# Two layers on eight cores: expert results gathered back by row, and the second attention's preparation chunk by chunk in the same program

## The chip, the cores and the metric

The kernel runs on all eight cores of one Trainium2 chip, cores 0 to 3 on one die and 4 to 7 on the other. Each core runs the same program; they exchange nothing. The metric is the device time of the slowest core in microseconds. A core has TensorE (matrix products, with a granted clock of 1.2 or 2.4 GHz), VectorE, ScalarE, GpSimd (POOL) and the queue engine SyncE (SP), each with its own in-order stream of instructions; they wait for each other through semaphores. DMAs are issued from SP (plain ones) and from POOL (those whose rows are given by an index in memory).

## What is computed

Two transformer layers on 2048 rows of 128 numbers, with a norm behind each sublayer. Cut to what matters here:

```python
x = norm(x + windowed_attention(x))            # layer 0, 16 heads of 8, window of 128 to each side
probs = softmax(x @ w_router); topk_w, topk_idx = top_k(probs, 2)       # 8 experts, 2 per row
h = gelu(einsum('te,ieh->tih', x, w1) + b1); out = einsum('tih,ihe->tie', h, w2) + b2
x = norm(x + sum over the two experts of weight * out)
scores = q k^T / 8, causal, 16 heads of 64                              # layer 1
x = norm(x + softmax(scores) v @ wo)
x = norm(x + routed experts (4 of 32) + shared expert)
```

Layer 0 is computed in full by every core. From the second attention on, a core computes only its own 256 rows: 16 of each tile of 128 rows. Keys and values need all 2048 rows, so the whole normed x is needed before the last of the attention, and its first 512 rows before the first.

## The kernel before

A tile is 128 rows; there are T = 16 tiles, in NC = 4 chunks of TB = 4. The program is a sequence of blocks, and all engines meet at the end of each block.

**First experts** (`layer0_experts`, from line 869). A router gives every row two experts. The 4096 pairs (row, expert) are sorted by expert into TILES0 = 39 tiles of 128 slots, each of one expert, with some slots empty. One-hot products (lines 1231 and 1009) turn slots into signed row numbers; `source` (which row a slot reads, line 1240) and `target` (to which row of `z_rows` it writes, empty slots to spare rows, lines 1278 to 1284) come from them. The loop over the 39 tiles then does, per tile: an indirect DMA on POOL that gathers 128 rows of x (line 950), a transpose, the first product, gelu, transposes, the second product, `result` (line 1267, VectorE, into one of four `out` buffers), and an indirect DMA on POOL that scatters the 128 results to `z_rows` by row and choice (line 962). When all 39 have landed, SP loads `z_rows` in eight plain DMAs, two per chunk (line 937). Per chunk, VectorE adds both results with their gates to x and takes the statistics (lines 1309 to 1320), ScalarE takes the root (1148), VectorE the reciprocal and bias, ScalarE the normed x (1151), TensorE transposes it (972) and ScalarE copies the transposed chunk (1088). Chunks follow each other in a pipeline. The loop's last step on TensorE (line 1449) is the product of the query and key weights, `wqk`, one 128x128 matrix per head.

**Second attention** (`layer1_attention`, from line 1485), a block of its own. First the core's own rows are picked out of all tiles (line 1578), turned (1583), and copied as high and low halves (`own_hi`, `own_lo`, each fp32 number as a sum of two reduced ones, so that a product is three matmuls, `product`, lines 864 to 866). `x_hi`, `x_lo`, `rows_hi`, `rows_lo` are the halves of all x, transposed and not. Then `qk` (lines 1593 to 1598): for each of 16 heads, `wqk` times the own rows, 256 columns at a time, two heads per PSUM bank, eight banks; ScalarE and VectorE take the halves `qk_hi` and `qk_lo` (1699, 1736). The own 256 rows times 16 heads are 4096 columns, in CHUNKS1 = 8 turns of 512 columns; turn order is ORDER1. Because attention is causal, turn m needs 2m + 2 key tiles: 72 units of (turn, key tile) in all.

`layer1_steps` (line 1356) writes the order of the units out by hand, the same for all engines. For each turn there are maxima first: 80 products of 128 queries with up to 512 keys (`rows`, line 1610) of which VectorE takes the maximum (1748), then a `peak` (1753) that collects them and a `shift` (1622, 1758) that puts the negated maxima into row 0 of `qk_hi`. Then per unit: `scores` (three matmuls), two exponentials on ScalarE (1711, 1712), their difference `p_lo` on POOL (1570), and, three units behind, `sums`. At the end of a turn come `denominator` and `mix`. Before the first unit stand the four maxima, the peak and the shift of the first turn; all other maxima are paced between the units, looking up to SHIFTS1 - 1 turns ahead:

```python
given = needed[0]
steps += maxima[:given] + [("shift", 0)]
...
        soon = range(turn + 1, min(turn + SHIFTS1, CHUNKS1))
```

SP loads the weights of the last experts (two DMAs of 3.3 MB, line 1476) when the own rows have been turned.

Of the kernel before, what the change touches and what calls it, by code (L numbers as in the profile page):

```python
# [7 lines left out]

# [81 lines left out]
class Chip:  # L90


    def __init__(self, nc, io, ctx):
# [9 lines left out]
        self.y_own, self.x_own = self.y[:, 0:TQ, :], self.y[:, TQ:2 * TQ, :]  # L103
        self.xT_own = self.y[:, 2 * TQ:3 * TQ, :].rearrange("p t e -> p (t e)")
# [53 lines left out]
PIECES0 = 4  # L158
HOT = 9
GATES_AT = 3  # L160
WK_AT = (9, 11, 13, 15)
SOURCE, OWNER, TARGET = 1, 2, 3
ROW_DMAS0 = 16 * K0
PAD_ROW, PAD_ROWS = K0 * S, 4
# [6 lines left out]
ROUTE_PAD = ROUTE_EXPERT + 1  # L171
ROUTE_COLS = ROUTE_PAD + COLS0


def route_constants():
# [6 lines left out]
    for k in range(K0):  # L182
        c[:, ROUTE_ID + k * T:ROUTE_ID + (k + 1) * T] = (1 - 2 * k) * (row[:, None] + P * np.arange(T)[None, :] + 1)
    c[:, ROUTE_EXPERT] = row % LOWER
    c[:, ROUTE_PAD:ROUTE_COLS] = PAD_ROW + np.arange(COLS0)[None, :] % PAD_ROWS * P + row[:, None]
# [3 lines left out]
class Experts0Weights:  # L189
# [5 lines left out]
    def __init__(self, chip):  # L195
        nc = chip.nc
        sb = lambda name, shape: chip.ctx.enter_context(nc.sbuf_tensor("f0_" + name, shape, F32))
        self.route, self.bias, self.router = sb("route", [P, ROUTE_PAD]), sb("bias", [P, F0 + E]), sb("w_router", [P, N0])
# [14 lines left out]
    def small(self, sp):  # L213
        io = self.chip.io
        sp.dma_start(self.route[:, :], io["route0"][:, :ROUTE_PAD]).then_inc(self.s_small, 16)
# [653 lines left out]
def layer0_experts(chip, experts, weights):  # L869

    nc, io, ps = chip.nc, chip.io, chip.ps
    with ExitStack() as ctx:
# [3 lines left out]
        NG, NXB, NOB = 6, 3, 4  # L876
        w1_hi, w1_lo, w2, marks, rows = experts.w1_hi, experts.w1_lo, experts.w2, experts.marks, experts.rows
# [6 lines left out]
        chosen, total, rec, gates = sb("chosen", [P, T, K0]), sb("total", [P, T]), sb("rec", [P, T]), sb("gates", [P, T, K0])  # L884
# [9 lines left out]
        signed, token, away, pad, pad_rows, target = (sb("signed", [P, COLS0]), sb("token", [P, COLS0]), sb("away", [P, COLS0]), sb("pad", [P, COLS0]),  # L894
                                                       sb("pad_rows", [P, COLS0]), sb("target", [P, COLS0], U32))
        n_bias = sb("n_bias", [P, T])
# [7 lines left out]
        z_rows = nc.dram_tensor("z_rows", (PAD_ROW + NOB * P, E), F32, kind="Internal").ap()  # L904
# [12 lines left out]
        HALF_PIECES = PIECES0 // 2  # L917
        PER = PAIRS0 // PIECES0
        EARLY = T // 2
        POOLED = 2  # L920

        with nc.Block() as block:
            @block.sync
# [1106 lines left out]
```

## Time and profile before

| | |
|---|---|
| time, median of 3 runs | 737.99 us (737.91 to 738.01) |
| the profiled execution | 733.5 us, span 731.3 us on the slowest core (core 3), spans of the others 722.9 to 730.4 us |
| TensorE busy | 594.5 us, 81% of the span, 3488 matmuls |
| VectorE busy | 433.3 us, 59% |
| ScalarE busy | 381.9 us, 52% |
| POOL busy | 287.6 us, 39% |
| DMA | 29.23 MB, 40 GB/s on the mean |

How to read the rows further on. Times are in us from the start of the span. A line of the timeline has: start, duration, engine, line of the kernel, operation, what it writes and reads with sizes, the number of merged instructions, and in square brackets the idle time before with what ended it. PE is TensorE, DVE is VectorE, ACT is ScalarE, SPq the queue engine. A row of busy times has: stretch, its length, then busy us and number of instructions for TensorE, its weight loads, VectorE, ScalarE and POOL, then the granted clock of TensorE (1.00 is 2.4 GHz, 0.50 is 1.2 GHz), the share of time in which the 16 DMA engines worked, and GB/s. A row of instructions of one line has: engine, operation, count, shortest, median and longest duration in ns, first and last start, shapes. A row of the page's groups has: busy us, mean ns of one, then the idle time before them with what ended most of it. Matmuls are pipelined and their ends modelled, so the distance from one to the next says more than their duration.

### The profile page before, as it was taken

What the parts mean: (1) busy time and instruction counts of PE and PEld (TensorE: products, weight loads), DVE (VectorE), ACT (ScalarE), POOL (GpSimd) and SP (SyncE); (2) the same over time, 40 slices, a digit from 0 to 9 for tenths busy, and PEclk for the clock granted to TensorE, in tenths of its full rate; (3) what the DMA queues carried; (4) which work ended last, traced back from release to release, by engine and by line L of the source; (5) the groups of instructions that cost most, each with busy time, mean ns of one, the idle gap of its engine ahead of it and who ended that gap; (6) DMA issues with size and microseconds to landing.
All of it is one profiled execution on the core that took longest, in us unless ns stands there. A gap on an engine that the chain in (4) does not pass through costs nothing. (4 is left out here: it accounts for less than half of the span.)

```text
span 731.3 us, 11189 instructions; the slowest of 8 cores (722.9 to 731.3 us)
## 1 busy us (share of the span) xinstructions
PE 594.5 (81%) x3488; PEld 432.0 (59%) x3488; DVE 433.3 (59%) x1288; ACT 381.9 (52%) x831; POOL 287.6 (39%) x325
## 2 busy tenths in 40 slices
PE   4695999999999987615987888926689899999796
PEld 1463656656566654514876776815456676677585
DVE  5069766966889963586453343466678764522334
ACT  2644478657856568572433343337334455574642
POOL 6000222322334348204564555400144576684351
PEclk9869899999999999756999899955798999999898
DMA  3202000200020340321111112142900000000000
GB/s 100 57 2 57 1 1 1 60 1 2 1 58 2 112 145 1 103 72 26 37 45 34 37 40 36 35 115 67 336 1 1 1 0 1 0 1 2 0 1 8
DMA packets 20075, 29.23 MB, mean 40 GB/s; under 512 B 2386, under 2 KB 14164, under 8 KB 19252
## 3 DMA queue, kind: packets, MB, share of 16 engines
q1 hardware_dynamic: 17524, 23.41, 11.2%
q0 software_dynamic: 2496, 5.12, 2.8%
q8 instruction: 31, 0.51, 0.3%
q14 instruction: 24, 0.20, 0.1%
HBM read 20.59 MB, written 3.74 MB: 33 GB/s over the span
## 5 line engine op out<-in xcount | busy, mean ns | idle before, releaser
L659 DVE CUSTOM_DVE_ANT_0 ps<-ps,const 128x384 f32<-128x384 f32 (+1 forms) x256 | 133.7, 565 | 32.0 <-PE ps L500 31.2
L608 ACT ACTIVATE a_probs<-ps 128x384 f32<-128x384 f32 (+1 forms) x256 | 110.2, 484 | 67.3 <-PE ps L518 66.4
L1570 POOL TENSOR_TENSOR a_p_lo<-a_probs,a_p_hi 128x512 fp32r<-128x512 f32 x72 | 88.7, 1236 | 73.0 <-ACT a_probs L1712 71.7
L518 PE MATMUL ps<-a_q_st,a_k_own 128*128 128x384 f32 (+1 forms) x256 | 93.2, 385 | 5.1 <-DVE a_row_max L659 5.0
L500 PE MATMUL ps<-a_k_own,a_q_st 128*128 128x384 f32 (+1 forms) x256 | 88.6, 368 | 9.7 <-DMA a_k_own<-a_k_st 4.9
L439 POOL TENSOR_SCALAR_AFFINE_SELECT a_probs<-a_probs 128x512 f32<-128x512 f32 x60 | 40.1, 669 | 128.1 <-ACT a_probs L608 128.1
L1711 ACT ACTIVATE a_p_hi<-ps 128x512 fp32r<-128x512 f32 x72 | 41.4, 574 | 75.4 <-PE ps L866 51.2
L518 PEld LDWEIGHTS ps<-a_q_st,a_k_own 128*128 128x128 f32 x256 | 47.6, 191 | 38.5 <-ACT a_probs L608 25.8
L443 POOL TENSOR_SCALAR_AFFINE_SELECT a_probs<-a_probs 128x512 f32<-128x512 f32 x60 | 38.7, 644 | 70.2 <-ACT a_probs L608 70.2
L1748 DVE TENSOR_REDUCE a_row_max<-ps 128x1 f32<-128x512 f32 (+3 forms) x80 | 47.9, 607 | 28.8 <-PE ps L1610 17.4
L500 PEld LDWEIGHTS ps<-a_k_own,a_q_st 128*128 128x128 f32 x256 | 48.8, 195 | 23.5 <-ACT a_vT L578 7.6
L1257 DVE TENSOR_TENSOR f_hT_lo<-ps,f_hT_hi 128x512 fp32r<-128x512 f32 x39 | 26.9, 691 | 57.7 <-ACT f_hT_hi L1133 43.0
L1127 ACT ACTIVATE f_hid<-ps 128x512 f32<-128x512 f32 x39 | 23.4, 599 | 72.3 <-PE ps L1028 41.1
L962 POOL DMA_INDIRECT z_rows<-f_out,f_target x39 | 38.6, 989 | 54.8 <-DVE f_out L1267 48.4
L534 PE MATMUL ps<-a_probs,a_v_pv 128*32 128x256 f32 (+2 forms) x704 | 53.0, 397 | 6.1 <-POOL a_probs L443 3.3
L950 POOL DMA_INDIRECT f_x_in<-x_rows,f_source x39 | 38.7, 991 | 37.0 <-DVE f_owner L1243 26.8
L1712 ACT ACTIVATE a_probs<-ps 128x512 f32<-128x512 f32 x72 | 41.0, 569 | 0.0
L1610 PE MATMUL ps<-a_x_hi,a_qk_hi 128*128 128x512 f32 (+3 forms) x80 | 32.8, 421 | 7.7 <-DVE a_row_max L1748 5.1
L659 DVE DVE_READ_ACCUMULATOR2_ANT a_row_max<- 128x1 f32 x256 | 36.3, 142 | 0.0
L1046 PE MATMUL ps<-f_w,f_hT_hi 128*128 x156 | 29.3, 312 | 6.9 <-ACT f_hT_hi L1133 6.9
L1773 DVE RECIPROCAL a_rec<-ps 128x512 f32<-128x512 f32 x8 | 26.9, 3358 | 7.3 <-PE ps L1660 7.3
L1650 PE MATMUL ps<-a_p_hi,a_rows_hi 128*128 128x512 f32 x72 | 30.2, 419 | 0.0
(307 smaller groups left out, 1375.7 us busy)
## 6 DMA issues: line engine op xcount, KB each, us to landing
f_w<-in_ffn SPq DMA_DIRECT2D x2, 3328.0 KB, 22.0
a_k_own<-a_k_st SPq DMA_DIRECT2D x16, 256.0 KB, 4.3
f_raw<-in_w SPq DMA_DIRECT2D x2, 2048.0 KB, 12.5
f_rows<-z_rows SPq DMA_DIRECT2D x8, 256.0 KB, 5.7
x<-in_x SPq DMA_DIRECT2D x4, 256.0 KB, 6.4
x_rows<-x SPq DMA_DIRECT2D x2, 512.0 KB, 3.9
f_x_in<-x_rows,f_source POOLq DMA_INDIRECT x39
z_rows<-f_out,f_target POOLq DMA_INDIRECT x39
```

Source lines behind the costliest of these rows:

```text
L439: nc.gpsimd.affine_select(out=pr[:, :, 0:P], in_=pr[:, :, 0:P], compare_op=ALU.is_gt, fill=0.0, base=0, pattern=[[0, G0], [1, P]], channel ...
L443: nc.gpsimd.affine_select(out=pr[:, :, 2 * P:], in_=pr[:, :, 2 * P:], compare_op=ALU.is_ge, fill=0.0, base=0, pattern=[[0, G0], [-1, P]], ...
L500: nc.tensor.matmul(bank[:, 0:(hi_t - lo + 1) * P], q_st[:, g % QB0, t * P:(t + 1) * P], k_own[:, b, a, lo * P:(hi_t + 1) * P], start=True, ...
L518: nc.tensor.matmul(ps[:, score_bank(u), (lo - kb + 1) * P:(hi_t - kb + 2) * P], k_own[:, b, a, kb * P:(kb + 1) * P], q_st[:, g % QB0, lo * ...
L534: last = nc.tensor.matmul(ps[quadrant(a), OUT_BANK + o % 2, u % TB * P:(v % TB + 1) * P], v_pv[:, b, kb, a, :], probs[:, (g * T + kb) % PB ...
L608: nc.scalar.activation(probs[:, (g * T + kb) % PB0, a, cols], ps[:, score_bank(u), cols], ACT.Exp, scale=SCALE0).then_inc(s_exp, 1)
L659: nc.vector.tensor_tensor_reduce(out=sc, in0=sc, in1=chip.const[:, CONST_MASK + (lo - t + 1) * P:CONST_MASK + (hi_t - t + 2) * P], scale=1 ...
L950: nc.gpsimd.indirect_dma_start(out=x_in[:, n % NG, :], out_offset=None, in_=x_rows[:, :], in_offset=bass.IndirectOffsetOnAxis(ap=source[:, ...
L1570: nc.gpsimd.tensor_tensor(p_lo[:, u % NLOW, lo:], probs[:, u % NRAW, lo:], p_hi[:, u % NPB, lo:].bitcast(F32), ALU.subtract).then_inc(s_p_ ...
L1711: nc.scalar.activation(p_hi[:, u % NPB, lo:], ps[:, SCORE_BANK + u % SCORE_BANKS, lo:], ACT.Exp, scale=SCALE1)
L1712: nc.scalar.activation(probs[:, u % NRAW, lo:], ps[:, SCORE_BANK + u % SCORE_BANKS, lo:], ACT.Exp, scale=SCALE1).then_inc(s_exp, 1)
L1748: nc.vector.reduce_max(row_max[:, t * HALVES1 + half, piece:piece + 1], ps[:, n % ROW_BANKS, 0:width], AX.X).then_inc(s_max, 1)
```

## The change

1. **Slots instead of signed ids.** A pair now remembers its slot (`target` = `slot`, a cast). Each of the 39 result tiles is stored as it is to 128 consecutive rows of `z_rows`, by a plain DMA on SP's queue; signs, spare rows and the six VectorE operations for them go. The results come back by 32 indirect DMAs on POOL, one for each tile and choice, each of 128 rows picked by `target`.
2. **One program.** `layer0_experts` no longer opens a block but returns its five engine programs, and `layer1_attention` runs them first in its own block. Each engine but TensorE, which waits for the results alone, then waits in `handed.over` for all 39 results and their stores.
3. **Chunk by chunk.** The fuse, norm, picking, turning, halving and `qk` of the second attention are steps of `layer1_steps`, run for one chunk after the other: `fuse`, `root`, `centre`, `pick`, `turn`, `norm`, then two `qk` groups, each 8 heads times 64 columns (24 matmuls), through the shared bank `SIDE_BANK` after the first chunk. `own` follows the last.
4. **Eight maxima ahead.** The maxima, peaks and shifts of the first two turns, 8 of the 80 maxima, stand between the steps of the second chunk. The pacing of the others looks at all later turns.
5. **Buffers and loads.** `p_lo` has 3 buffers instead of 4; `den` and `rec` have one instead of two; the subtraction for `wv` (`values`) moves to unit 16. One half of the last experts' weights is loaded when the stores are done, the other when the fuses are.

The diff, cut to its core:

```diff
+        def sync(sp):
...
+            weights.sync(sp)
+            for n in range(TILES0):
+                sp.wait_ge(s_out, n + 1)
+                sp.dma_start(z_rows[n * P:(n + 1) * P, :], out[:, n % NOB, :]).then_inc(s_out_dma[n % NOB], 16)
...
-                pool.wait_ge(s_found, TARGET)
-                for n in range(TILES0):
-                    if n + NG < TILES0:
-                        gather(n + NG)
-                    pool.wait_ge(s_out, n + 1)
-                    nc.gpsimd.indirect_dma_start(out=z_rows[:, :], out_offset=bass.IndirectOffsetOnAxis(ap=target[:, n:n + 1], axis=0),
-                                                 in_=out[:, n % NOB, :], in_offset=None).then_inc(s_out_dma[n % NOB], 16)
+            for n in range(NG, TILES0):
+                gather(n)
...
+    def over(self, engine):
+
+        engine.wait_ge(self.s_out, TILES0)
+        self.stored(engine)
...
+    steps = [(what, 0) for what in ("fuse", "root", "centre", "pick", "turn", "norm")]
+    given, shifts, divided = 0, 0, 0
+    for c in range(NC):
+        following = [(what, c + 1) for what in ("root", "centre", "pick", "turn", "norm")] if c + 1 < NC else []
+        steps += [("qk", 2 * c)] + ([("fuse", c + 1)] if following else []) + [("qk", 2 * c + 1)] + following[:1]
+        limit = needed[2 * c + 1] if 2 * c + 1 < ROWS_BEFORE else given
+        share = -(-(limit - given) // 4)
+        for step in following[1:]:
+            steps.append(step)
+            steps += maxima[given:min(given + share, limit)]
+            given = min(given + share, limit)
+            while ("peak", shifts) in steps and shifts < ROWS_BEFORE:
+                steps.append(("shift", shifts))
+                shifts += 1
+    steps.append(("own", 0))
...
-        soon = range(turn + 1, min(turn + SHIFTS1, CHUNKS1))
+        soon = range(turn + 1, CHUNKS1)
...
-        NPB, NLOW, NRAW = 5, 4, 2
+        NPB, NLOW, NRAW = 5, 3, 2
...
+        PICK_BANK, TURN_BANK, NORM_BANK = ([bank] + [SIDE_BANK] * (NC - 1) for bank in (1, 2, 0))
+        QK_BANK = [3, 1] + [SIDE_BANK] * (2 * NC - 2)
...
+                before.sync(sp)
+                handed.over(sp)
+                later.load_units(sp, 1)
+                sp.wait_ge(s_fused, 2 * T)
+                later.sync(sp)
+                later.load_units(sp, 0)
...
+                def back(t, k):
+                    nc.gpsimd.indirect_dma_start(out=rows[:, k, t, :], out_offset=None, in_=handed.z_rows[:, :],
+                                                 in_offset=bass.IndirectOffsetOnAxis(ap=handed.target[:, k * T + t:k * T + t + 1], axis=0)
+                                                 ).then_inc(s_back[t // TB], 16)
+
+                handed.over(pool)
+                for t in range(T):
+                    for k in range(K0):
+                        back(t, k)
...
+                    elif what == "qk":
+
+                        if n == 0:
+                            pe.wait_ge(s_wlo, H1 // TB)
+                        if n % 2 == 0:
+                            pe.wait_ge(s_own_lo, n // 2 + 1)
+                            if n:
+                                pe.wait_ge(s_xlo, n + 1)
+                        elif n > 1:
+                            pe.wait_ge(s_lo, n)
+                        else:
+                            pe.wait_ge(s_own_sb, 1)
+                        mine = own_of(n // 2)
+                        for j, h in enumerate(range(H1)[heads_of(n)]):
+                            last = product(nc, ps[:, QK_BANK[n], j * OWN_COLS:(j + 1) * OWN_COLS], wqk_hi[:, h, :], wqk_lo[:, h, :], own_hi[:, mine], own_lo[:, mine])
+                        last.then_inc(s_qk, 1)
...
+                    if what == "fuse":
+                        dve.wait_ge(s_back[n], 16 * K0 * TB)
```

## Rows read from the trace of the kernel before

**Rows 1.** Busy time by stretch, core 3; columns explained above.

```profile
472.00:500.00 28.00, 9.79 (x60) 6.01 (x64) 14.61 (x75) 10.46 (x24) 1.30 (x3) 0.61 0.31 80
500.00:521.00 21.00, 14.29 (x95) 11.15 (x88) 15.97 (x28) 12.91 (x25) 0.12 (x1) 0.66 0.62 202
521.00:560.00 39.00, 34.60 (x148) 23.87 (x149) 27.76 (x43) 14.23 (x29) 16.82 (x14) 0.85 0.22 81
```

**Rows 2.** Timeline at the end of the first expert loop, columns explained above.

```profile
471.45 0.42 DVE L1267 TENSOR_REDUCE f_out<-ps 128x128 f32<-128x256 f32 x1 [0.57 <-PE ps L1050]
472.39 0.97 POOL L962 DMA_INDIRECT z_rows<-f_out,f_target  x1 [0.27 <-issue]
475.58 6.65 SPq L937 DMA_DIRECT2D f_rows<-z_rows  x8
480.47 1.14 DVE L1309 SCALAR_TENSOR_TENSOR y<-f_rows,f_gates,x 128x128 f32<-128x128 f32 x4 [8.59 <-DMA f_rows<-z_rows]
```

**Rows 3.** Timeline, the first maximum and the first scores of the units.

```profile
515.42 0.59 PE L1610 MATMUL ps<-a_x_hi,a_qk_hi 128*128 128x384 f32 x1 [2.56 <-DVE a_qk_lo L1736]
520.80 0.80 PE L864 MATMUL ps<-a_qk_hi,a_x_hi 128*128 128x512 f32 x1 [0.77 <-DVE a_qk_hi L1758]
```

**Rows 4.** Timeline, gathers on POOL at the start of the loop.

```profile
331.05 1.20 POOL L950 DMA_INDIRECT f_x_in<-x_rows,f_source  x1 [26.78 <-DVE f_owner L1243]
333.85 0.45 PE L1016 MATMUL ps<-const,f_x_in 128*128 128x128 f32 x1 [4.44 <-DMA f_x_in<-x_rows,f_source]
335.37 0.97 POOL L950 DMA_INDIRECT f_x_in<-x_rows,f_source  x1 [0.27 <-issue]
```

**Rows 5.** Instructions of line 1267 on core 4, columns explained above.

```profile
L1267 DVE TENSOR_REDUCE f_out<-ps x39: 411/415/425, 345.6 to 447.9; 128x128 f32<-128x256 f32 x39
```

**Rows 6.** DMA issues: queue, count, KB each, median us to landing.

```profile
f_w<-in_ffn SPq DMA_DIRECT2D x2, 3328.0 KB, 22.0
...
out<-y SPq DMA_DIRECT2D x1, 128.0 KB, 1.8
```

**Rows 7.** Timeline, first chunk of the norm after the experts.

```profile
483.35 0.37 DVE L1320 BATCH_NORM_AGGREGATE ln_mv<-ln_stats 128x2 f32<-128x6 f32 x4
483.75 0.30 ACT L1148 ACTIVATE ln_std<-ln_mv,eps 128x4 f32<-128x4 f32 x1 [12.63 <-DVE ln_mv L1320]
484.49 1.65 ACT L1151 ACTIVATE x<-y,f_n_bias,ln_rstd 128x128 f32<-128x128 f32 x4 [0.45 <-DVE f_n_bias L1324]
```

**Rows 8.** Timeline, own rows picked and turned, low halves of x.

```profile
499.49 1.93 PE L1578 MATMUL ps<-x,const 128*32 128x128 f32 x32 [1.12 <-PEq L922]
502.13 1.11 PE L1583 MATMUL ps<-const,y 128*128 128x128 f32 x4 [0.71 <-ACT y L1684]
505.33 2.49 DVE L1733 TENSOR_TENSOR a_x_lo<-xT,a_x_hi 128x512 fp32r<-128x512 f32 x4
```

**Rows 9.** Timeline, small matmuls, and the two halves of one qk bank.

```profile
327.52 0.72 PE L1009 MATMUL ps<-f_ids,f_marks 128*128 128x40 f16 x16 [0.68 <-DVE f_marks L1231]
471.93 2.82 PE L1449 MATMUL ps<-a_wk,a_wq 64*128 64x128 f32 x32 [0.52 <-DVE f_out L1267]
507.15 0.60 ACT L1699 ACTIVATE a_qk_hi<-ps 128x512 fp32r<-128x512 f32 x1 [0.23 <-PE ps L866]
507.79 0.69 DVE L1736 TENSOR_TENSOR a_qk_lo<-ps,a_qk_hi 128x512 fp32r<-128x512 f32 x1
```

**Rows 10.** The page's costliest groups, the maxima; columns explained above.

```profile
L1748 DVE TENSOR_REDUCE a_row_max<-ps 128x1 f32<-128x512 f32 (+3 forms) x80 | 47.9, 607 | 28.8 <-PE ps L1610 17.4
```

**Rows 11.** Waits of core 3: who waited for whom, us, times, longest.

```profile
ACT f_hid L1127 <- remote: 20.0, 6, 3.9
```

**Rows 12.** Span and mean granted TensorE clock of a core.

```profile
core 4: 730.4 us, clock 0.856
```

**Rows 13.** Busy time of core 4 over its units, columns as in rows 1.

```profile
500.00:658.00 158.00, 148.96 (x595) 109.78 (x593) 84.25 (x113) 74.78 (x144) 91.28 (x74) 0.81 0.04 14
```

**Rows 14.** Instructions of line 1711 on core 3, columns as in rows 5.

```profile
L1711 ACT ACTIVATE a_p_hi<-ps x72: 383/598/602, 522.5 to 664.3; 128x512 fp32r<-128x512 f32 x64, 128x256 fp32r<-128x256 f32 x8
```

More of the change, by code:

```diff
@@ L1353, in last_unit @@
     return UNIT_OF[turn, (ORDER1[turn] + 1) * CHUNK_TILES - 1]
+ROWS_BEFORE = 2
 def layer1_steps():
-    steps = []
-    first_unit = [UNIT_OF[turn, 0] for turn in range(CHUNKS1)]
     maxima = []
@@ L1363, in layer1_steps @@
     needed = [maxima.index(("peak", turn)) + 1 for turn in range(CHUNKS1)]
-    given = needed[0]
-    steps += maxima[:given] + [("shift", 0)]
-    shifts, divided = 1, 0
+    first_unit = [UNIT_OF[turn, 0] for turn in range(CHUNKS1)]
+    steps = [(what, 0) for what in ("fuse", "root", "centre", "pick", "turn", "norm")]
[13 more added lines that the diff above has]
+    steps.append(("own", 0))
     for u, (turn, kt) in enumerate(UNITS1):
+        while shifts <= turn:
+            steps.append(("shift", shifts))
+            shifts += 1
         steps.append(("scores", u))
@@ L1482, in gpsimd, with layer1_attention @@
             self.chip.nc.gpsimd.tensor_copy(self.owner[:, self.load(n), :], self.units[:, self.load(n), E1_OWNER:E1_DOWN]).then_inc(self.s_owners, 1)
-def layer1_attention(chip, weights, later, own):
+def layer1_attention(chip, weights, later, own, handed, before):
     nc, io, ps = chip.nc, chip.io, chip.ps
@@ L1575, in _ @@
             def _(pe):
-                for t in range(T):
-                    quadrant = slice(t % TB * Q0, (t % TB + 1) * Q0)
-                    last = nc.tensor.matmul(ps[quadrant, 0, t // TB * P:(t // TB + 1) * P], chip.const[:, CONST_SELECT:CONST_SELECT + Q0], chip.x[:, t, :],
-                                            start=True, stop=True, skip_group_check=True)
-                last.then_inc(s_own, 1)
-                pe.wait_ge(s_own_sb, 1)
-                for b in range(T // TB):
-                    last = nc.tensor.transpose(ps[:, 1, tile(b)], spread[:, b, :], chip.ident)
@@ L1659, in _ @@
                             pe.wait_ge(s_rec, n)
-                        nc.tensor.matmul(ps[:, DEN_BANK, :], ones[0:1, :], den[:, n % 2, :], start=True, stop=True).then_inc(s_den, 1)
+                        nc.tensor.matmul(ps[:, DEN_BANK, :], ones[0:1, :], den[:, :], start=True, stop=True).then_inc(s_den, 1)
                 pe.wait_ge(s_wv, 1)
@@ L1682, in _ @@
             def _(act):
[L1683 to L1684 removed]
+                before.scalar(act)
+                handed.over(act)
                 for n in range(H1 // TB):
@@ L1721, in _ @@
             def _(dve):
+                before.vector(dve)
+                handed.over(dve)
                 nc.vector.tensor_copy(ident_bf[:, :], chip.ident).then_inc(s_const, 1)
```

999 lines of the change are left out of this document (509 added, 490 removed).

## The prediction, made before the changed kernel was run

> **What bounds the kernel now.** I read the busy times by stage first, then the timeline of the seam between the first expert loop and the attention units, since the diff leaves the loop and the unit stage almost alone. The profiled execution took 733.5 us for a span of 731.3 us, 4.5 us under the 737.99 us median of the runs shown, so my sum is made against 733.5 and 4.5 is added at the end. In the stage table [rows 1] TensorE is busy for 34.6 of 39 us once the attention units run, but only 9.8 of 28 us between the last expert tile and 500 us, and VectorE 14.6: that seam is a chain of short dependent steps, in which no engine is full. It begins when the last expert result is reduced (471.45 + 0.42 = 471.87, call it T0), passes the scatter on POOL, its landing and the loads on SP's queue (475.58) and the first fused tile at 480.47 [rows 2], and ends with the first scores at 520.80 [rows 3]. So the seam costs 520.80 - 471.87 = 48.9 us. Whatever the change does there is on the path of the end: nothing else runs beside it.
>
> **The change part by part, in order of time.**
>
> Slots instead of signed ids: six small VectorE steps and one DMA go, one cast comes. Before the loop this takes two steps of about 0.2 us off the path and four more that stand ahead of the w2 halves; I put -1.2 us, bounds 0 and -1.5.
>
> The loop: the 39 scatters leave POOL's queue for SP's, behind the four weight loads. A gather on POOL takes 0.97 us plus 0.27 us before the next [rows 4], a scatter the same [rows 2], so POOL had 2.48 us of work per tile. On core 4 the loop of 39 tiles took 447.9 - 345.6 = 102.3 us [rows 5], 2.69 a tile, longer than POOL needs and with ScalarE and TensorE handing over without it. I take 0; bounds -3, for gathers that had stood behind a scatter, and 0, since a store of 2 us is short against the 7.5 us after which its buffer is wanted again.
>
> End of the loop, T0 to the start of the gathers back: all four engines now wait for 39 results and their stores. The only row of a plain store is the kernel's output, 128 KB in 1.8 us [rows 6]; with its issue 2.1 us, so 474.0.
>
> The gathers back: 32 indirect DMAs on POOL, one by one, at 0.97 + 0.27 = 1.24 us [rows 4]: 39.7 us, where eight plain loads needed 4.9 us to the first use (475.58 to 480.47) [rows 2]. From issue to use takes 333.85 - 331.05 = 2.8 us [rows 4], so the eight of a chunk are usable 7 x 1.24 + 2.8 = 11.5 us after 474.0, at 485.5, and the next chunks at 495.5, 505.4 and 515.3. While VectorE worked on SBUF the first of these instructions took 1.20 us instead of 0.97; at that price the four dates slip by up to 2, 4, 6 and 8 us. The Trainium skill, page "SBUF — State Buffer", section "SBUF: two separate sides", says that a gather's descriptors wait while a VectorE copy in its fast mode holds that port; only three such casts stand here, ahead of the first fuse, so by it the dates would slip by less than 1 us and the sum stay. Half of the second expert weights now load beside the first gathers, 3.3 MB; two such loads landed in 22 us (median of both) [rows 6]. I add 0 to chunk 0 and keep up to 5 us for the range.
>
> One chunk through the prologue. Each step waits for the one before, and banks and `spread` are single. Per chunk: fuse, sixteen overlapping instructions from 480.47 to 483.35 + 0.37 = 483.72, 3.25 [rows 2, 7]; root to centre 484.49 - 483.75 = 0.74; four centres 1.65 [rows 7]; pick, four of the sixteen that took 1.93, 0.75 with the start [rows 8]; copy 0.33, turn 0.45, two small copies 0.55, all three estimates from the 0.30 of a small ScalarE instruction [rows 7] and a quarter of the four transposes; four transposes 1.11 + 0.1 = 1.2 [rows 8]; x_hi 0.65 (as the 0.60 copy of 512 columns) [rows 9]; x_lo 0.72 (2.49 for four plus the start) [rows 8]. Then two `qk` groups. Before, 48 matmuls of 256 columns made all of qk; now it is 8 groups of 24 matmuls with only 64 columns each, 192 in all, and every one needs its own load of 128 weight columns. No row has this shape. Bounds per matmul: 0.045 us (16-bit weights, 16 in 0.72) and 0.088 us (fp32 weights, 128 columns, 32 in 2.82) at the high clock, and twice that at 1.2 GHz [rows 9]; so 1.1 to 2.1, or 2.2 to 4.2 us a group. I take 3.0: the granted clock of this seam was 0.61 and 0.66 on the mean [rows 1], so mostly the low level, 1.2 GHz, and the new bursts are no longer than the gaps between them. The Trainium skill, page "TensorE: Matmul & The Clock Gate", section "LDWEIGHTS (loading the stationary operand)", gives 128/1.2 = 107 ns for such a weight load, an estimate of 2.6 us a group; by it the sum would be 3 us less.
>
> A group then goes through ScalarE (0.65) and VectorE (0.72) before its partner may write the shared bank, and VectorE runs the next chunk's fuse between the two halves. A chunk's period from one first qk to the next is therefore 3.0 + 1.37 (first group), 3.0 + 0.65 (second; it covers the 3.25 of the fuse), 0.72, root to x_lo 0.74 + 1.68 + 0.75 + 0.33 + 0.45 + 0.55 + 1.2 + 0.65 + 0.72 = 7.07: together 15.8 us. That is more than the 9.9 us in which eight gathers are issued, so from chunk 1 on the gathers are hidden and the chain is what is late next.
>
> Sum. Chunk 0 lands 485.5; fuse to transposes 8.4: 493.9; qk 0 and its two halves 4.4: 498.3; fuse 1, half of qk 1, root and centre 3.25 + 0.72 + 0.74 + 1.68: 504.7; then pick to x_lo with the eight maxima, two peaks and two shifts threaded in, 4.7 + 4.6 = 9.3 (before, four maxima and a shift took 520.80 - 515.42 = 5.4 by themselves, so some 10 us of work, which I take as half hidden in ScalarE's steps) [rows 3]: 514.0. Two periods of 15.8: 545.6. qk 6 and 7, 4.4 each, and the `own` step 1.25: 555.6. First scores then start 34.8 us later than the 520.80 of before. The granted clock may rise inside some bursts: -3.
>
> The units: four small maxima, a peak and a shift less in the first four units, where VectorE is busy 27.8 of 39 us [rows 1]; mean 0.607 us a maximum [rows 10], these narrow ones less: -2.4. `p_lo` has three buffers instead of four; with sums three units behind, the wait that this adds is met when the exponentials are done, 0. `den` and `rec` get single, in an order that VectorE keeps anyway, 0. `values` (1.2 us) only moves. If the third buffer did bind, it could cost some 0.1 us a unit, 7 us over 72. The last weights are issued at about 541 and are first wanted at unit 30: hidden.
>
> Net: +34.8 - 3 - 1.2 - 2.4 = +28.2 us; 733.5 + 28.2 = 761.7, and 4.5 more is 766.
>
> **The rivals.**
>
> *Gather-bound prologue.* If a 64-column group costs the 1.1 us bound and the clock is high, the period is about 12.3 us and chunk 0 ends early; the maxima fit into waits. First scores at about 540, +19; with -1.2, -2.4 and -3 in the loop, 750. The extreme of it, every chunk hidden under POOL, is 515.3 + 3.25 + 7.07 + 2 x 2.5 + 1.1 = 532, +11, or 742. For it: 192 matmuls are little work. Against: the clock of [rows 1] and one bank.
>
> *Late gathers and dear groups.* 4.2 us a group, chunk 0 5 us late from the weight load: eight groups add 9.6, so +43 instead of +28: 781. For it: DMA busy 0.62 in the stage that loads these weights now [rows 1]. Against: gathers are small.
>
> *Faster, through the loop.* Core 3 waits 20.0 us in six waits of ScalarE that end with an outside event [rows 11]; core 4 shows no such wait, and has its last result at 447.9 against 471.45 [rows 2, 5]. If scatters on POOL cause that, cores of the first die gain 20 us, with nothing for core 4, which ends at 730.4 by a granted clock of 0.81 in its units [rows 12, 13]. The kernel gets faster only if that clock lifts too (its 158 us of units against 664.3 - 522.5 = 141.8 and some 4 of ends on core 3 [rows 13, 14], so -12) and the prologue stays under about +12, the gather-bound extreme: 738 - 12 - 3.6 + 11 = 733. It decides from a prologue below +16. Small chance.
>
> *The overlap isn't there.* The programs are one, but each engine runs in order and waits for the whole loop (`over`), so nothing starts before T0; that is already in my sum and not a further case.
>
> **How the numbers follow.** Chain-bound, 752 to 776: 0.65. Gather-bound, 742 to 752: 0.12. Late and dear, 776 to 790: 0.17. Faster: 0.03; the rest, 0.03, is within the other gaps or no change. The likeliest is 766. The range takes the whole of that case, the upper four tenths of the gather-bound one (0.05) and two thirds of the dear one (0.11), 748 to 785, and leaves out 0.19. About 0.2% (1.5 us) is what a measurement of this kernel can tell from no change: faster 0.03, same 0.02, slower 0.95.
>
> **What would show it.** After the last result, 32 POOL indirect DMAs at 1.24 us, the last starting near 513; TensorE's granted clock near 0.5 until 555; each pair of qk groups 15 to 16 us after the one before, with first the period and not a DMA ending VectorE's wait at the second, third and fourth fuse; 24 matmuls of 64 columns in 3.0 us; first scores 84 us after the last result instead of 49; the first to the last exponential about 139 us apart instead of 141.8 [rows 14]. Wrong if fuse waits end with the gathers, if a group takes under 2 us, or if the loop's length on the first die falls by more than 3 us.

## The result and the profile after

The changed kernel takes 774.67 us (median of four runs, 772.20 to 777.97) against 738.00: ratio 1.0495, 95% interval 1.0445 to 1.0546. It is 5% slower; I had forecast 766. In some executions the cores of one die or both run some per cent longer at a lower granted clock: the ratios here leave these out, the medians do not. The profiled execution is the 777.97 one, with a span of 776.2 us. Spans and granted TensorE clock of the cores after the change:

```profile
core 0: 769.1 us, clock 0.863
...
core 3: 776.2 us, clock 0.864
core 4: 752.2 us, clock 0.872
...
die 0 (median of its cores): 772.0 us, clock 0.864
die 1 (median of its cores): 753.5 us, clock 0.873
```

One die now ends 18 us after the other. First the end of the first expert loop, by the 39 results (the row that answers to [rows 5]; the first line is core 3, the second core 4, the third core 3 of the kernel before):

```profile
L1265 DVE TENSOR_REDUCE f_out<-ps x39: 414/415/425, 348.5 to 442.9; 128x128 f32<-128x256 f32 x39
```
```profile
L1265 DVE TENSOR_REDUCE f_out<-ps x39: 415/415/425, 345.7 to 441.6; 128x128 f32<-128x256 f32 x39
```
```profile
L1267 DVE TENSOR_REDUCE f_out<-ps x39: 414/416/427, 345.7 to 471.4; 128x128 f32<-128x256 f32 x39
```

The loop takes 94.4 us on core 3 where it took 125.7, and 95.9 on core 4 where it took 102.3. Busy time between 345 and 440 us on core 3, before and then after (PE, PEld, DVE, ACT, POOL, granted clock, DMA share, GB/s):

```profile
345.00:440.00 95.00, 82.09 (x498) 71.74 (x498) 40.93 (x117) 34.34 (x81) 52.93 (x54) 0.93 0.13 38
```
```profile
345.00:440.00 95.00, 94.29 (x656) 86.71 (x656) 53.38 (x153) 45.66 (x108) 27.65 (x30) 1.00 0.29 47
```

TensorE was busy for 82 of 95 us and is now for 94: the loop has become TensorE's own. The waits of [rows 11] are gone from ScalarE's list; of its waits on outside events in the loop one is left, of 2.4 us. Then the seam, from the timeline of core 3 after the change (start, duration, instruction, idle time before it; it answers to [rows 2, 3, 7]):

```profile
442.86 0.42 DVE L1265 TENSOR_REDUCE f_out<-ps 128x128 f32<-128x256 f32 x1 [0.57 <-PE ps L1068]
...
447.30 1.00 POOL L1574 DMA_INDIRECT f_rows<-z_rows,f_target  x1 [27.48 <-DMA z_rows<-f_out]
...
462.31 1.14 DVE L1794 SCALAR_TENSOR_TENSOR y<-f_rows,f_gates,x 128x128 f32<-128x128 f32 x4 [12.44 <-DMA f_rows<-z_rows,f_target]
...
471.62 0.40 PE L865 MATMUL ps<-a_own_hi,a_wqk_hi 128*128 128x64 f32 x1
471.83 0.40 PE L866 MATMUL ps<-a_own_lo,a_wqk_hi 128*128 128x64 f32 x1
...
481.05 0.21 PE L867 MATMUL ps<-a_own_hi,a_wqk_lo 128*128 128x64 f32 x1 [3.42 <-issue]
...
485.42 0.21 PE L866 MATMUL ps<-a_own_lo,a_wqk_hi 128*128 128x64 f32 x1 [2.70 <-issue]
488.33 0.21 PE L867 MATMUL ps<-a_own_hi,a_wqk_lo 128*128 128x64 f32 x1 [2.70 <-issue]
```

Three things are to be read here. The first gather starts 4 us after the last result and the first fuse 19. The 64-column matmuls come every 0.213 us. And from 477 to 492 us TensorE waits between single matmuls of one group "for nothing that the profile shows": nine such gaps, the longest 3.4 us; core 4 has none and has both qk groups of the chunk behind it at 477. I call this stretch the hole. The waits of core 3 in the seam (us in total, times, longest) name it from ScalarE's side and from that of the weight loads. The third row is a later stretch of the seam, in which the granted clock is the low level, 1.2 GHz, throughout (0.53 over the whole seam):

```profile
ACT a_qk_hi L1759 <- remote: 15.0, 1, 15.0
...
PEld ps L865 <- issue: 10.2, 8, 2.6
```
```profile
521.00:560.00 39.00, 25.28 (x121) 22.70 (x122) 9.54 (x32) 8.85 (x23) 0.00 (x0) 0.50 0.32 102
```

Last the units, by the exponentials of core 3 (it answers to [rows 14]) and the gathers back:

```profile
L1770 ACT ACTIVATE a_p_hi<-ps x72: 384/598/602, 564.7 to 702.7; 128x512 fp32r<-128x512 f32 x64, 128x256 fp32r<-128x256 f32 x8
...
L1574 POOL DMA_INDIRECT f_rows<-z_rows,f_target x32: 940/944/1027, 447.3 to 485.2; - x32
```

So on core 3, which ends last in both profiles: first result 2.8 us later, loop 31.3 shorter, last result to first exponential 121.8 instead of 51.1 us (+70.7), units 138.0 instead of 141.8 (-3.8), the rest 73.5 instead of 67.0 (+6.5; the granted clock of that last stretch is 0.82 where it was 0.92, and on core 4, at 0.96, the rest is 66.5). The sum, +44.9, is the difference of the spans. Below, "seam" is always the time from the last result to the first exponential: 49.5 to 52.6 us on all cores before, and after the change 104.2 to 105.7 on cores 4 to 7 and 119.7 to 121.8 on cores 0 to 3.

### The profile page after: what moved, and what is told of

Its sections match the earlier page's. It is cut to its first block and busy times, and to the rows that moved or that the text cites. A ratio compares the mean times of both kernels' runs of the same rounds, so it can differ in the third digit from the quotient of the medians.

```text
span 776.2 us, 11520 instructions; the slowest of 8 cores (750.4 to 776.2 us)
## 1 busy us (share of the span) xinstructions
PE 621.4 (80%) x3632; PEld 464.4 (60%) x3632; DVE 431.4 (56%) x1288; ACT 381.2 (49%) x836; POOL 278.0 (36%) x317
## 5 line engine op out<-in xcount | busy, mean ns | idle before, releaser
L1574 POOL DMA_INDIRECT f_rows<-z_rows,f_target x32 | 30.3, 948 | 35.7 <-DMA z_rows<-f_out 27.5
L865 PE MATMUL ps<-a_own_hi,a_wqk_hi 128*128 128x64 f32 x64 | 25.2, 393 | 10.3 <-DVE a_qk_lo L1824 4.2
L1759 ACT ACTIVATE a_qk_hi<-ps 128x512 fp32r<-128x512 f32 x8 | 4.8, 597 | 52.9 <-PE ps L867 37.9
```

## The experiments

Each is an edit of the kernel before or of the changed kernel. The times of the kernel before beside them are 736.4 to 737.3 us. Not every chip has its stalling die at the same place. It is cores 0 to 3 where the change was timed and in experiments 1, 2, 5, 8 and the two paced kernels of 7; it is cores 4 to 7 in experiments 3, 4, 6 and the first kernel of 7, which share a chip. It is the same die there in the kernel before (in its fastest run on that chip 704 to 714 us for cores 0 to 3 and 725 to 730 for the others). I call them the stalling and the other die.

**1. The loop alone.** Plain stores in the kernel before, from SP (behind `weights.sync`) and then from POOL (in the place of the scatter). Both leave out the sort back: rows reach the wrong tokens.

```diff
-                    nc.gpsimd.indirect_dma_start(out=z_rows[:, :], out_offset=bass.IndirectOffsetOnAxis(ap=target[:, n:n + 1], axis=0),
-                                                 in_=out[:, n % NOB, :], in_offset=None).then_inc(s_out_dma[n % NOB], 16)
...
+                for n in range(TILES0):
+                    sp.wait_ge(s_out, n + 1)
+                    sp.dma_start(z_rows[n * P:(n + 1) * P, :], out[:, n % NOB, :]).then_inc(s_out_dma[n % NOB], 16)
```

> The kernel before, with one part of the change alone: the 39 scatters of expert results by row on POOL's queue become 39 plain stores by slot on SP's queue. The eight plain loads back read the same places as before, so tokens get wrong rows: the sort back is left out, the time is that of the loop and the old seam. Theory A, the scatters on POOL held the loop up, on cores 0 to 3 by some 28 us and on cores 4 to 7 by some 6: the loop takes 94 to 97 us from first to last result on every core (before 125.7 on core 3, 102.3 on core 4), TensorE is busy for nearly all of it, the seam stays at 47 to 50 us, the time is 706 to 722. Theory B, my prediction's own: the loop stays within 3 us of its length, 735 to 738, and the shorter loop of the changed kernel comes from another part of the change.

> As the kernel with plain stores on SP's queue, but the 39 plain stores by slot are issued by POOL, in the place of the scatters; the sort back is left out here too. It tells which property of the scatter cost the loop. If it is POOL's own time (2.48 us of issue per tile, gather and store, against 2.4 of TensorE) or its queue: POOL still pays about 1 us a store and the loop of core 3 stays at 115 to 126 us, time 730 to 738. If it is the writes to 128 scattered rows and their descriptors: the loop falls to 95 to 98 us on all cores, time 706 to 722, as with SP.

From SP: 710.01 us, ratio 0.9634 (0.9606 to 0.9662). From POOL: 718.72, ratio 0.9747 (0.9716 to 0.9779). The results of core 3, from SP and from POOL:

```profile
L1267 DVE TENSOR_REDUCE f_out<-ps x39: 411/414/425, 349.9 to 444.5; 128x128 f32<-128x256 f32 x39
```
```profile
L1266 DVE TENSOR_REDUCE f_out<-ps x39: 411/414/425, 347.8 to 447.7; 128x128 f32<-128x256 f32 x39
```

94.2 to 96.1 us on all eight cores from SP, the loop of the changed kernel exactly; 99.9 to 100.8 on all eight from POOL, with the old seam (49.7 to 52.1) in both. So the scatters and nothing else of the change made the loop long. Some 5 us of it come already with a plain store that POOL issues. Why is not shown: a plain store takes POOL 0.58 us and a scatter 0.97, but POOL is busy for only 53 of 100 us in that kernel. On the stalling die another 16 to 25 us come by being scatters, and up to 8 on the other. Of my two theories for the POOL kernel the second had the time (706 to 722) but not the loop: it is 5 us longer than with SP, not 1 and not 25.

**2. The weight load beside the gathers.**

```diff
+                sp.wait_ge(s_fused, 2 * T)
                 later.load_units(sp, 1)
-                sp.wait_ge(s_fused, 2 * T)
```

> The changed kernel with one edit: the load of the second half of the expert weights (3.3 MB) moves behind the last fused tile, out of the 40 us in which the 32 gathers run. Theory A, this load is what makes the first chunk late (fuse 19 us after the last result instead of 14) and what starves TensorE of instructions on cores 0 to 3 in the middle of the second qk group (15 us): then the first fuse comes 4 to 5 us earlier on every core, the hole of about 15 us in TensorE's qk matmuls on cores 0 to 3 goes, the two dies end within 5 us of each other, and the time falls from 774.7 to 752 to 758. Rival B, the gathers themselves starve TensorE: the first fuse comes 4 us earlier, the hole stays at 12 to 17 us on cores 0 to 3, time 768 to 772. Rival C, the load is neutral for both: 774.

775.36 us, ratio 1.0519 (1.0488 to 1.0549): nothing gained. Counted from the first gather, the first fuse does come 2.4 to 3.9 us earlier on every core (14.2 to 16.0 us after the last result instead of 16.8 to 19.4), and on the other die the seam shortens from 104.2 to 105.7 to 101.5 to 103.3. On the stalling die the hole only starts earlier and ends as before, and the seam stays 120.4 to 123.9. The load delays chunk 0 by 2.4 to 3.9 us, as my range had it, but is not what opens the hole.

**3. Plain loads back instead of gathers.** They stand on SP, ahead of the weights. The sort back is left out here too.

```diff
-                        back(t, k)
...
+                for c in range(NC):
+                    for k in range(K0):
+                        sp.dma_start(rows[:, k, tiles_of(c), :], kept[:, k, tiles_of(c), :]).then_inc(s_back[c], 16)
```

> The changed kernel with the 32 gathers replaced by the 8 plain loads of before on SP's queue (rows of the wrong tokens: the sort back is left out). It prices the gathers and tells whether they cause the 15 us hole in TensorE's instructions on cores 0 to 3. If they do: no hole, the dies end within 4 us of each other, first fuse 8 to 10 us after the last result, and from it the chain of core 4 (85.6 us from first fuse to first exponential when the weights load late, 87.4 in the changed kernel): first exponential 94 to 97 us after the last result on all cores, time 747 to 753. If the hole stays (10 us or more of TensorE waiting for instructions in the qk groups on cores 0 to 3), its cause is the straight-line code of 192 matmuls itself: 762 to 768.

748.78 us, ratio 1.0144 (1.0047 to 1.0240), as the first theory had it. The results and the exponentials of core 4, which is of the stalling die here:

```profile
L1265 DVE TENSOR_REDUCE f_out<-ps x39: 411/415/425, 346.8 to 441.3; 128x128 f32<-128x256 f32 x39
L1770 ACT ACTIVATE a_p_hi<-ps x72: 383/598/602, 535.3 to 672.1; 128x512 fp32r<-128x512 f32 x64, 128x256 fp32r<-128x256 f32 x8
```

The seam is 94.0 to 95.2 us on all eight cores, and in it neither TensorE nor ScalarE nor VectorE waits for nothing that the profile shows: there is no hole. The gathers cost the other die 10 us and the stalling one 26; even without them this prologue is 44 us longer than the old one.

**4. Gathers at another pace.**

```diff
+                        if t >= TB:
+                            if (t, k) > (TB, 0):
+                                pool.wait_ge(s_pace, (t - TB) * K0 + k)
+                            nc.gpsimd.memset(probs[:, :, :], 0.0).then_inc(s_pace, 1)
                         back(t, k)
```

> The changed kernel with a write of 1024 columns of scratch on POOL ahead of each of the 24 gathers of chunks 1 to 3, so that they go out every 2 to 2.5 us, about the pace of the gathers in the expert loop, instead of every 1.22 us. Complete computation. Theory, it is the rate of the indirect DMAs that starves cores 0 to 3 of instructions (the loop before had two of them every 2.5 us and stalled there, the loop after has one and does not): the hole of 15 us shrinks to under 5, the later chunks still come in time for a period of 20 us, cores 0 to 3 follow cores 4 to 7, time 756 to 762. Rival, any indirect DMA beside straight-line matmuls does it: the hole is spread over a longer time, stalls sum to 15 us or more, and the time is 775 to 795.

758.80 us, inside the 756 to 762 of the theory. POOL of core 4 in this kernel, and the gathers of core 3:

```profile
458.40 0.96 POOL L1585 MEMSET a_probs<- 128x1024 f32 x1
459.54 0.95 POOL L1575 DMA_INDIRECT f_rows<-z_rows,f_target  x1 [0.17 <-issue]
460.48 0.97 POOL L1585 MEMSET a_probs<- 128x1024 f32 x1
461.62 0.95 POOL L1575 DMA_INDIRECT f_rows<-z_rows,f_target  x1 [0.17 <-issue]
```
```profile
L1575 POOL DMA_INDIRECT f_rows<-z_rows,f_target x32: 940/950/1404, 445.8 to 504.9; - x32
```

The gathers last 20 us longer, and the kernel is 16 us faster: with one every 2.08 us both dies have a seam of 104.4 to 106.8 and end at 754 to 755 (medians of their cores). The hole is the work of indirect DMAs in close sequence.

**5. The width of the qk matmuls, with their number kept.**

```diff
-                            last = product(nc, ps[:, QK_BANK[n], j * OWN_COLS:(j + 1) * OWN_COLS], wqk_hi[:, h, :], wqk_lo[:, h, :], own_hi[:, mine], own_lo[:, mine])
+                            to = ps[:, QK_BANK[n], j // 4 * 4 * OWN_COLS:(j // 4 + 1) * 4 * OWN_COLS]
+                            last = product(nc, to, wqk_hi[:, h, :], wqk_lo[:, h, :], wide(own_hi), wide(own_lo))
```

(`wide` reads the 64 columns four times.)

> The changed kernel with every matmul of the qk groups fed four times its 64 columns (256, each column read four times, results of four heads written over each other): qk comes out wrong, the number of matmuls and all waits stay. It tells what sets the 0.213 us from one 64-column matmul to the next at the low clock. Theory A, a matmul of this data type with weights of its own takes as long for 64 columns as for 256 (the 256-column ones of the kernel before also came every 0.213 us at the low clock): nothing changes, time within 2 us of 774.7, matmuls every 0.213 us. Rival B, the time goes by the columns: 0.213 for 64 makes 0.85 us for 256, a group takes 20 us instead of 5.1, eight of them add 100 us or more, 875. Rival C, the load of the weights sets it and columns hide under it up to some number below 256: between the two, some 0.25 to 0.4 us a matmul, 785 to 810.

762.24 us: four times the columns, and 12 us faster (the changed kernel's runs go from 772). Core 3 inside one group, and the seam's busy times of core 4 with 256 columns and then with 64:

```profile
471.28 0.41 PE L867 MATMUL ps<-a_own_hi,a_wqk_lo 128*128 128x256 f32 x1
471.49 0.37 PE L865 MATMUL ps<-a_own_hi,a_wqk_hi 128*128 128x256 f32 x1
471.70 0.28 PE L866 MATMUL ps<-a_own_lo,a_wqk_hi 128*128 128x256 f32 x1
471.82 0.28 PE L867 MATMUL ps<-a_own_hi,a_wqk_lo 128*128 128x256 f32 x1
```
```profile
443.00:536.00 93.00, 48.24 (x307) 40.99 (x307) 34.15 (x116) 23.67 (x55) 30.55 (x33) 0.72 0.34 104
```
```profile
443.00:545.00 102.00, 59.54 (x298) 52.05 (x295) 33.90 (x115) 23.38 (x55) 30.93 (x33) 0.52 0.30 94
```

At the low clock a matmul comes every 0.213 us with either width: theory A. But I had left out the clock. In the kernel with 256 columns it rises to the high level (0.12 us a matmul) behind 13 matmuls of the first group on core 3, and the seam of core 4 has 0.72 on the mean; in the changed kernel it has 0.52. The seam of the other die is 93.4 to 96.1 us, 10 less than with 64 columns.

**6. Four maxima ahead instead of eight.**

```diff
-ROWS_BEFORE = 2
+ROWS_BEFORE = 1
...
-        limit = needed[2 * c + 1] if 2 * c + 1 < ROWS_BEFORE else given
+        limit = needed[ROWS_BEFORE - 1] if c == 0 else given
```

> The changed kernel with 4 of the 80 maxima ahead of the units instead of 8, as before the change. My prediction put the eight at 4.6 us in the prologue and gave 2.4 us back in the units for four of them. By it this kernel has its first exponential 2 to 3 us earlier and its units 2.4 us longer: within 1 us of 774.7. If the four cost nothing in the prologue because they fall into waits of the chain, it is 2 to 3 us slower, 777; if the units do not gain by them, 2 us faster, 772.

775.54 us, no difference. On the other die the seam is 101.4 to 102.6 (3 us less) and the units 138.7 to 141.8 (138.2 to 139.4 with eight): what the four cost ahead, the units give back.

**7. The qk products of 256 columns again, and then the pace.** The chunks go one by one through fuse, norm and pick beside the gathers; then 8 groups of 6 matmuls, each group in a bank of its own; four maxima ahead.

```diff
+    steps = [(what, c) for c in range(NC) for what in ("fuse", "root", "centre", "pick", "turn", "norm")] + [("own", 0)]
+    steps += [("qk", n) for n in range(2 * NC)]
...
+        QK_BANK = [3, 5, 6, 7, 4, 1, 2, 0]
...
+                            last = product(nc, ps[:, QK_BANK[n], j * SQ:(j + 1) * SQ], wqk_hi[:, h, :], wqk_lo[:, h, :], own_hi[:, :], own_lo[:, :])
```

> The changed kernel with the qk products made as before the change: the chunks go one after the other through fuse, norm, pick and transposes while the gathers run, and then 8 groups of 6 matmuls with 256 columns each make qk (48 matmuls in all instead of 192), each group in a bank of its own, and four maxima stand ahead of the units. Complete computation. Theory, the cost of the seam is the 192 matmuls and their single bank, and the gathers alone would cost only their length: last gather issued 41 to 43 us after the last result, 11 us of the last chunk's chain, qk to first exponential 15 to 16 us as before: first exponential 70 to 76 us after the last result instead of 122 (core 3) and 105 (core 4); with the short loop the time is 724 to 740. It is then faster than the kernel before by up to 2%. Rival, cores 0 to 3 also stall here while gathers run, and the chunks slip by more than the 10 us that each has: first exponential 85 to 95 us after the last result on cores 0 to 3 only, 742 to 752.

743.64 us, ratio to the kernel before 1.0056 (0.9997 to 1.0114). The seam of the other die is 70.5 to 72.6 us, as the theory had it; that of the stalling die 81.0 to 88.3, near the rival's 85 to 95. This edit changes the width, the number and the banks of the matmuls and the order of the steps together; what each is worth here was not tried. Two versions with a scratch write of 512 and of 256 columns ahead of the 24 later gathers:

> The kernel with the qk products of 256 columns, and in it a write of 512 columns of scratch on POOL (0.48 us, half of the 0.96 that 1024 columns took) ahead of each gather of chunks 1 to 3: one gather every 1.60 us, between the 1.24 at which one die stalls and the 2.08 at which none does. Complete computation. If no die stalls at this pace, the last gather is 24 x 0.36 = 8.6 us later than on the good die of the unpaced kernel (span 722), and both dies take 722 + 8.6 = 731 us, 733 with what lies around the span: faster than the unpaced one (743) by 10 and about even with the kernel before (736). If the stall only begins to give way here, the slow die still ends 5 us or more behind the other, at 738 to 748.

> As the kernel with one gather every 1.60 us, but with 256 columns of scratch ahead of each: 0.24 us, one gather every 1.36 us. The good die ends 24 x 0.12 = 3 us later than unpaced, at 725. If the stall needs a gather more often than this, both dies end at 725 and the time is 727, the fastest complete kernel so far; if it goes down by steps with the pace, the slow die keeps some 5 to 10 of its 12 to 17 us, and the time is 733 to 742; if it is all there still, 743 to 746.

With 512 columns 737.17 us, ratio 1.0008 (0.9973 to 1.0043); with 256 columns **730.87 us, ratio 0.9940 (0.9913 to 0.9967)**: 0.6% under the kernel before, and far under the changed one. The dies of the latter, and its POOL:

```profile
die 0 (median of its cores): 728.2 us, clock 0.889
die 1 (median of its cores): 723.6 us, clock 0.895
```
```profile
457.26 0.33 POOL L1574 MEMSET a_probs<- 128x256 f32 x1
457.75 0.95 POOL L1564 DMA_INDIRECT f_rows<-z_rows,f_target  x1 [0.17 <-issue]
458.70 0.33 POOL L1574 MEMSET a_probs<- 128x256 f32 x1
459.19 0.95 POOL L1564 DMA_INDIRECT f_rows<-z_rows,f_target  x1 [0.17 <-issue]
```

A write of 256 columns takes 0.33 us, not my 0.24, so the pace is 1.44 us. The time stands between the 727 of no stall and the 733 to 742 of a part of it. The seams are 72.0 to 76.0 on all cores (76.8 to 80.1 with 512 columns). TensorE shows no gap of the kind any more, but three cores of the stalling die keep some: their ScalarE and VectorE wait 5 to 13 us in all for nothing that the profile shows or for outside events, where no core of the kernel with 512 columns has more than 2.2. So most of the stall goes between one gather every 1.24 us and one every 1.44. The unpaced kernel ran on another chip than these two, though on theirs, too, the kernel before has a stalling die.

**8. The same pace in the loop before, scatters kept.** One scratch write ahead of each indirect DMA, or only one a tile.

```diff
+                    pace(2 * n)
                     if n + NG < TILES0:
                         gather(n + NG)
+                    pace(2 * n + 1)
                     pool.wait_ge(s_out, n + 1)
```

> The kernel before, complete, with nothing of the change: only a write of 256 columns of scratch on POOL (0.24 us) ahead of each of the 33 gathers and 39 scatters of the loop, so that no two indirect DMAs start less than 1.36 us apart. If the stall of one die comes from indirect DMAs every 1.24 us and stops at 1.36, as in the prologue, then the loop of 39 tiles takes 39 x 2.72 = 106 us on every core, where the slow die took 116 to 126 and the good one 102: the slow die gains 10 to 20 us and both end at 712 to 722, 3% faster than the kernel before without a gather back. If the scatters stall the die by something else (their writes), the loop of the slow die stays at 116 us or more, and with a slower POOL it is 738 to 745.

> As the kernel before with a scratch write ahead of each indirect DMA of the loop, but with one 256-column write a tile only, between the gather and the scatter, so that the scatter still is followed by the next gather after 1.24 us. POOL has 2.6 us a tile, as the good die took already (102 us in all). If the mean rate counts, half of the gain: 718 to 728. If each pair of neighbours counts, little: 732 to 738. If it is enough, it beats the fully paced one, at 710 to 718.

731.94 us, ratio 0.9932 (0.9892 to 0.9972), with two writes; 737.83, ratio 1.0018 (0.9990 to 1.0046), with one, inside the 732 to 738 that I had if each pair of neighbours counts. With two the time is in neither range (712 to 722, 738 to 745). The results of core 1 and of core 4 with two writes:

```profile
L1276 DVE TENSOR_REDUCE f_out<-ps x39: 415/416/426, 345.1 to 466.2; 128x128 f32<-128x256 f32 x39
```
```profile
L1276 DVE TENSOR_REDUCE f_out<-ps x39: 411/416/425, 347.1 to 458.8; 128x128 f32<-128x256 f32 x39
```

With two, the loop takes 111.3 to 112.2 us on the other die, where my 106 had the write at 0.24 again (two indirect DMAs and two writes now take POOL 2.9 us a tile, 39 of them 113), and 115.5 to 121.1 on the stalling die, where the kernel before had 116.8 to 125.7. The difference between the dies falls from some 18 us to 4 to 10 but doesn't go. With one write it stays: 104.4 to 107.3 us on the other die and 113.4 to 127.7 on the stalling one. So for scatters the pace is part of the cause at most; what the rest is, no run here tells. Note what this does to experiment 7: the kernel before with paced DMAs and nothing of the change takes 731.9 us (ratio 0.9932), the paced kernel there 730.9 (0.9940). Once both are paced, no gain of the change can be told from none.

## Why the prediction came near, and where it was wrong

The forecast had its parts wrong in both directions, and they nearly cancelled. That the time fell 9 us from 766, inside the range, is luck. One of the three signs of being wrong that the prediction names came true: it allowed the loop of the first die 3 us, and the loop fell by 31.

- **The loop: wrong, by 31 us on core 3.** I took 0 with a bound of -3; it was 28 beyond the bound. The argument was that POOL's 2.48 us a tile lay under the 2.69 of core 4; but the scatters cost core 4 6 us too, and on core 3 they stalled the engines [rows 11], which I had read and named as the rival "Faster, through the loop", with a small chance, and left out of the sum. Its mechanism came true, with 31 us instead of its 20 on core 3 and 6 on core 4, for which it had nothing (experiment 1); its conclusion, a faster kernel, did not, as the prologue was far above the +16 from which it would decide. The exponentials of core 4's units, too, last 139.4 us after the change (546.3 to 685.7), where they lasted 153.1 before, at the clock of 0.81 of [rows 13].
- **Store landing and gathers.** The prediction counts from the end of the last result. From there the gathers started after 2.4 to 4.0 us (I had 2.1). They took 0.944 us each (median) and came every 1.22 to 1.27 on the mean: right, and the 1.20 us that I feared beside VectorE's work did not become the rule. The first fuse of core 4 came after 16.8 us instead of 13.6: 0.3 us of it the start, 3 the weight load (experiment 2), inside my 0 to 5.
- **The small steps of a chunk: right.** Root to centre 0.74, centres 1.65, copies 0.6, x_lo 0.7, as priced.
- **The qk group: the mis-sized term.** 24 matmuls at 0.213 us are 5.1 us, above the upper bound of 4.2. I had bounded by 16-bit and fp32 matmuls [rows 9], and misread one of them: the 16-bit ones, which I put at the high clock, ran at a granted clock of 0.50, so their 0.045 us was a price at the low one. And the kernel before runs this very type with 256 columns. Its core 3 has them every 0.213 us at the low clock and every 0.12 at the high one:

```profile
507.13 0.42 PE L865 MATMUL ps<-a_own_lo,a_wqk_hi 128*128 128x256 f32 x1
507.34 0.41 PE L866 MATMUL ps<-a_own_hi,a_wqk_lo 128*128 128x256 f32 x1
...
511.29 0.28 PE L864 MATMUL ps<-a_own_hi,a_wqk_hi 128*128 128x256 f32 x1
511.41 0.28 PE L865 MATMUL ps<-a_own_lo,a_wqk_hi 128*128 128x256 f32 x1
```

I held 64 columns to be cheaper, and they are not. The Trainium skill's page "TensorE: Matmul & The Clock Gate", section "LDWEIGHTS (loading the stationary operand)", led to 2.6 us a group; the trace has twice that, and decides. Eight groups make 8 x 2.1 = 17 us.
- **The period.** Core 4 starts the high halves of qk 4 and 6 at 515.18 and 535.23: 20.05 us a chunk, and 15.8 + 2 x 2.1 = 20.0. But for the size of the groups the chain of a period was right; chunks 1 to 3 never waited for a gather on that die. Eight maxima add 22.9 - 20.05 = 2.8 us between qk 0 and qk 2, where I had 4.6.
- **The clock.** Near 0.5 until the units, as the signs had it; the 3 us that I gave back for bursts at the high level did not come. They came with 256 columns (0.72 instead of 0.52, experiment 5).
- **The sum for core 4.** First scores 102.5 us after the end of the last result (544.60 - 442.07) against 83.7 without the clock's 3: 3.2 (fuse) + 16.8 (groups) - 1.8 (maxima) = 18.2 of the 18.8.
- **The hole on one die: not in the prediction at all**, 15 to 17 us. No step of mine let a gather delay an engine that doesn't use it, though [rows 11] has waits of the same kind.
- **The units.** 138.0 us instead of 141.8 on core 3: I had 139. `p_lo` in three buffers cost nothing: ScalarE's wait for it shrank from 2.2 to 0.2 us. The id simplification (-1.2) isn't to be seen: the first result comes at 348.5 instead of 345.7 on core 3 and at 345.7 instead of 345.6 on core 4.

Together, on core 3: 31 us of gain in the loop that the forecast did not have, against 38 us of cost in the seam that it did not have either (19 of groups, fuse and maxima, 3 of clock, 16 of the hole). Some 9 us more stand outside both, most of them in the last stretch with its lower clock. That makes the 16 us by which the profiled execution (777.97) lies over the 761.7 that I had for it; against the median, with the 4.5 us that I had added, the forecast was 9 us low. Each of the two large errors is over three times that 9.

## What to carry to other kernels

Before cutting a group of matmuls by columns to start it earlier, look for the same data type at another width in the trace: here a quarter of the columns cost a whole matmul, four times over, and the seam had a granted clock of 0.52 where four times the columns had 0.72. A change that removes one kind of DMA from a loop is to be costed on the core where outside waits stand, not on the one where they don't. And when an engine off the critical path issues indirect DMAs back to back, try slowing it down: idle writes of 0.33 us between the gathers took 13 us off the kernel of experiment 7 (743.64 to 730.87, on two chips). Then slow it down in the kernel before as well, or the comparison credits the change with what the pace alone gives.

## What the runs showed of the hardware

- With indirect DMAs every 1.24 us, the engines of one die wait for nothing that the profile shows: gaps of up to 3.4 us between single matmuls on core 3 of the changed kernel, and waits of ScalarE and VectorE. The cores of the other die have none of this. With one every 1.44 us TensorE's gaps are gone and some waits of the others remain; with one every 1.60 at most 2.2 us of them do (on two cores of the kernel with one every 2.08, up to 4.5). A loop with one gather and one plain DMA a tile on POOL takes the same on both dies (99.9 to 100.8 us). Which die it is differs from chip to chip. That the instructions themselves arrive late is my reading of these waits; it wasn't tried apart.
- With fp32r data, a matmul with weights of its own comes every 0.213 us at the low clock for 64 columns and for 256. Over the seam of core 4 the granted clock was 0.52 with 64 columns and 0.72 with 256.
- A scratch write on POOL takes 0.33 us for 256 columns and 0.96 for 1024.
